# Source one-hots of a pair of edge chunks: one comparison of two bfloat16 tensors in place of two comparisons with a scalar

### Which function is being tuned?

```python
edge_index = jnp.stack([src, dst])          # 21250 edges
xn = _layernorm(x, axis=-1)
...
row, col = (edge_index[0], edge_index[1])
deg = jax.ops.segment_sum(ew, col_f, num_segments=n)
norm = dinv[row_f] * ew * dinv[col_f]
h = x @ W
msg = h[row_f] * norm[:, None]
out = jax.ops.segment_sum(msg, col_f, num_segments=n)
```

### Which lines change?

A bfloat16 copy of the source numbers, `srcb`, is made once ahead of the loop. In the loop the two comparisons of the bfloat16 iota with a float32 scalar for each partition become one comparison of 128x256 elements, in which both operands are bfloat16 tensors with broadcast views: the iota is repeated for the two chunks, and each source number along its 128 columns. The key one-hot stays as it is.

```diff
-                     ("iota_src", [P, P], BF16), ("iota_key", [P, T * WIN]),
+                     ("iota_src", [P, P], BF16), ("srcb", [P, CH], BF16), ("iota_key", [P, T * WIN]),
...
             def onehots(g):
                 slot_free(v, g)
-                for c in range(2):
-                    ins = v.tensor_scalar(onehot_[:, g % SLOTS, c, :], iota_src[:], srclo[:, 2 * g + c:2 * g + c + 1], None, ALU.is_equal)
-                ins.then_inc(S["oh_src"], 1)
+                v.tensor_tensor(onehot_[:, g % SLOTS], iota_src[:].rearrange("p (c n) -> p c n", c=1).broadcast_to([P, 2, P]),
+                                srcb[:, 2 * g:2 * g + 2].rearrange("p (c n) -> p c n", n=1).broadcast_to([P, 2, P]), ALU.is_equal).then_inc(S["oh_src"], 1)
                 v.tensor_scalar(roh(g, 1), iota_key[:], key[:, 2 * g + 1:2 * g + 2], None,
                                 ALU.is_equal).then_inc(S["oh_dve"], 1)
+
+            step(v.tensor_copy(srcb[:], srclo[:]))
```

More of the change, by code:

```diff
@@ L165, in build @@
                      ("res", [P, T, 2]), ("nmr2", [P, T])])
-        srclo, key, whl, iota_src, iota_key = (RE[n] for n in ("srclo", "key", "whl", "iota_src", "iota_key"))
+        srclo, key, whl, iota_src, iota_key, srcb = (RE[n] for n in ("srclo", "key", "whl", "iota_src", "iota_key", "srcb"))
         rest = RE["rest"]
```

### What does the profiler show before the change?

How to read it: one execution, slowest core, us unless ns; L and a number is a source line. 1 busy time by engine, 2 the same in 40 slices (tenths; PEclk the granted TensorE clock), 3 DMA queues, 4 the chain that set the end, 5 groups by cost and what they waited for, 6 DMA issues and landing times.

```text
span 587.8 us, 8713 instructions
## 1 busy us (share of the span) xinstructions
PE 551.5 (94%) x2921; PEld 451.3 (77%) x2921; DVE 466.7 (79%) x1049; ACT 320.8 (55%) x615; POOL 283.7 (48%) x317
## 2 busy tenths in 40 slices
PE   3888999999989999999999999999998999999997
PEld 2666888888878787888886766778876788788887
DVE  7978899989968688676998778668758786668985
ACT  6467889877855462213124765546455886423252
POOL 4664777777767414553843791002303673041562
PEclk9799999999989999999999999999999999999989
DMA  9400000000002021013004020000002000030004
GB/s 317 160 2 1 2 1 2 2 1 1 2 0 74 1 71 33 21 37 84 18 15 152 2 71 1 0 1 2 0 2 89 2 0 2 2 89 2 1 18 158
DMA packets 15079, 21.12 MB, mean 36 GB/s; under 512 B 3293, under 2 KB 6033, under 8 KB 15035
## 3 DMA queue, kind: packets, MB, share of 16 engines
q1 hardware_dynamic: 13674, 17.94, 9.6%
q10 hardware_dynamic: 1360, 2.62, 1.3%
HBM read 18.00 MB, written 2.56 MB: 35 GB/s over the span
## 4 chain that ended last, share of the span: by engine, by line
PE 66%; DVE 19%; issue 5%; ACT 5%; POOL 4%; DVEq 0%; POOLq 0%; ACTq 0%
PE p L2237 8%; PE p L2072 5%; PE pH L2088 5%; PE pQ L2088 4%; PE pQ L2357 4%; PE p L2357 4%; PE p L2088 4%; POOL qx L1209 2%; PE pH L2249 2%; DVE p L1512 2%; PE p L2322 2%; PE pH L2555 2%; PE pQ L2249 2%; PE pQ L2555 2%; POOL xT L1197 2%
## 5 line engine op out<-in xcount | busy, mean ns | idle before, releaser
L1028 POOL TENSOR_TENSOR Loh<-onehot,whl 128x512 fp32r<-128x512 bf16 x85 | 89.4, 1052 | 40.9 <-DVE onehot L1412 40.9
L2237 PE MATMUL p<-G,ATs 128*128 128x512 f32 x300 | 70.5, 391 | 0.0
L2237 PEld LDWEIGHTS p<-G,ATs 128*128 128x128 f32 x300 | 55.9, 188 | 11.6 <-issue 0.2
L2072 PEld LDWEIGHTS p<-Roh,Loh 128*128 128x128 f32 x340 | 50.5, 192 | 14.1 <-issue 6.6
L1412 DVE TENSOR_SCALAR onehot<-iota_src,srclo 128x128 bf16<-128x128 bf16 x170 | 57.5, 378 | 0.7 <-DVE flagint L1424 0.7
L2072 PE MATMUL p<-Roh,Loh 128*128 128x200 f32 x340 | 51.4, 274 | 2.8 <-DVE AT L1443 2.3
L2088 PE MATMUL pQ<-wsl,xT 128*128 128x512 f32 x168 | 49.2, 424 | 4.7 <-DVE xT L1316 2.6
L2088 PE MATMUL pH<-wsl,xT 128*128 128x512 f32 x168 | 47.8, 414 | 1.0 <-DVE xT L1316 1.0
L580 ACT ACTIVATE away<-iota_key,key 128x200 f32<-128x200 f32 x85 | 38.6, 454 | 13.6 <-PE p L2072 13.5
L1443 DVE TENSOR_TENSOR AT<-AT,p 128x200 f32 x85 | 30.1, 355 | 14.0 <-PE p L2072 12.5
L582 ACT ACTIVATE Roh<-away,onesf 128x200 fp32r<-128x200 f32 x85 | 39.4, 463 | 2.8
(11 more groups left out here) (659 smaller groups left out, 1445.7 us busy)
## 6 DMA issues: line engine op xcount, KB each, us to landing
xb<-in_x SPq DMA_DIRECT2D x9, 256.0 KB, 2.6
out<-nodes SPq DMA_DIRECT2D x9, 256.0 KB
raw<-in_L_mix_w_qkv SPq DMA_DIRECT2D x2, 1024.0 KB, 5.0
wraw<-in_L_mix_w_qkv ACTq DMA_DIRECT2D x2, 512.0 KB, 4.7
wraw<-in_L_mix_w_qkv ACTq DMA_DIRECT2D x1, 1024.0 KB, 8.7
nodes<-in_x SPq DMA_DIRECT2D x1, 1024.0 KB, 9.8
wraw<-in_L_mix_w_qkv SPq DMA_DIRECT2D x1, 1024.0 KB, 12.0
wraw<-in_L_gnn_W SPq DMA_DIRECT2D x1, 1024.0 KB, 14.2
```

What stands on the lines that cost most here:

```text
L1028: pool.tensor_tensor(Loh[:, g % SLOTS], o, w, ALU.mult).then_inc(S["oh_pool"], 1)
L2072: ins = pe.matmul(pW[g % 2][:, 0:T * WIN], Loh[:, g % SLOTS, c, part, :], roh(g, c), start=(c + part == 0), stop=(c + part == 2))
L2237: ins = pe.matmul(pG[u][:, :], ATs[:, u, x, s_, :], G[:, y, s_, :], start=(s_ + n == 0), stop=(s_ == T - 1 and n == 2))
```

### What were the times without the change?

| what | us |
|---|---|
| median of 3 runs | 589.72 |
| lowest, highest | 587.36, 590.27 |
| profiled execution, its own time | 589.59 |
| profiled execution, span | 587.8 |
| TensorE matmul busy | 551.5 (94%) |
| VectorE busy | 466.7 (79%) |
| ScalarE busy | 320.8 (55%) |
| GpSimd busy | 283.7 (48%) |

### What did the forecast say?

The prediction took TensorE to bound the stage from about 50 to 172 us. It subtracted 0.5 us at the key subtraction and 1 us of small waits from 589.7 us, giving 588.2 us, between 585.0 and 591.5.

### Did it help?

Run time went up by 0.62%.

| what | before | after |
|---|---|---|
| median of 20 runs, us | 587.75 | 591.71 |
| lowest to highest, us | 586.35 to 590.27 | 588.88 to 595.29 |
| profiled execution, its own time, us | 589.59 | 590.78 |
| profiled execution, span, us | 587.8 | 589.0 |
| VectorE busy, us | 466.7 | 472.0 |

The ratio of after to before is 1.0062, 95% interval 1.0049 to 1.0076: slower by 0.5 to 0.8%. Before is measured here with its first three runs, whose median was 589.72 us, and seventeen more.

The account below looks back on a forecast made before the run.

Parts of the forecast that it names:

- TensorE bounds this stage: Stage from about 50 to 172 us: TensorE busy for all of 15.00 us between 150 and 165 us, so little gain expected.
- 0.41 us, if no lock holds it: Source one-hots in the loop: estimated time of the new 256-element comparison, from a 200-element addition averaging 355 ns.
- the old pair's 0.76 us: Source one-hots in the loop: two old comparisons at their profiled average of 378 ns, 756 ns for a pair.
- the 29 us of VectorE time: Loop over 85 pairs: VectorE time the change would remove, about 0.3 us less for each pair.
- 0.5 us at the key subtraction: Before 172.71 us, where TensorE idled 2.04 us for the keys' low part: an earlier one-hot brings the subtraction forward 0.5 us.
- 1 us elsewhere: Small waits of TensorE for VectorE elsewhere: may give back 1 us.
- The other side that the prediction named: Loop: comparison and GpSimd multiplication exclude one another, 1.46 us a pair, kernel near 592.5 us; slower by over 0.5% had chance 0.16.

### Why was the prediction wrong?

The prediction was 588.2 us, between 585.0 and 591.5, a saving of 1.5 us from a median of 589.7 us over three runs. With twenty runs each, the kernel went from 587.75 to 591.71 us, ratio 1.0062 (1.0049 to 1.0076): it lost 4.0 us.

**The main cause** is the length of the comparison once it is released. VectorE compares to make the one-hots, and GpSimd multiplies them. A source comparison that starts while GpSimd multiplies ends only after the multiplication has ended (72 of 72 before, 73 of 74 after), and GpSimd's next multiplication needs that comparison. So what is left of the comparison after the release lies in full on a cycle of the two engines. It grew from 0.21 to 0.28 us, and the cycle from 1.35 to 1.42 us. For the 73 pairs that waited this would be 5 us; 2.55 us of it reached the end of the stage in the profiled executions. Six kernels that differ in how the comparison is made (in the first GpSimd also reads the one-hots at a stride of two, at no cost: 1055 ns) fall in one order (medians over the pairs that waited, and over the distances between multiplications, worked out from the start and length of each instruction in the traces):

| source comparison | left after the wait, us | period of the pairs, us | kernel, us |
|---|---|---|---|
| one of two tensors, no operand repeated innermost | 0.15 | 1.29 | 584.65 |
| two with a scalar (before) | 0.21 | 1.35 | 587.75 |
| two with a scalar, the cast added | 0.21 | 1.35 | 588.16 |
| one of two tensors (the change) | 0.28 | 1.42 | 591.71 |
| two with a scalar, four-byte iota | 0.28 | 1.41 | 592.13 |
| two of two tensors | 0.35 | 1.49 | 597.98 |

**"TensorE bounds this stage": right only in part.** Between 150 and 165 us TensorE was busy for all of 15.00 us before, but the cycle of VectorE and GpSimd had very little slack behind it: it ran at 1.35 us a pair in the stretches where the pairs waited, against 121.6 / 84 = 1.45 us on average. At 1.42 us TensorE was busy for 14.79 us of the same window, and the stage's closing reduction began at 183.20 us in place of 180.65. With GpSimd's multiplication halved (the low parts left out after the first four pairs) the old and the new comparison give 585.2 and 585.8 us, so the cycle, not VectorE's load by itself, carries the loss. These kernels also show that the 15.00 us of before was no limit: with the old comparison and half the multiplication TensorE did 96 matmuls in that window and not 93, and the closing reduction began 4.4 us earlier, of which a stretch at half clock explains at most 1.7. So the cycle already held the stage back before the change.

**"0.41 us, if no lock holds it": the estimate was right and the condition false.** This is the step that failed: the prediction set the new comparison's free time against the old pair's 0.76 us, which includes the old pair's wait. Their difference is 0.35 us a pair (the prediction rounds it to 0.3, though its 29 us uses 0.35). The free comparison takes 0.408 us, though in proportion to the 0.355 us for 200 elements it would be 0.45, and the prediction does not say how it came to 0.41. The free old pair takes 0.41 us as well. The prediction saw that the old pair seemed to wait for GpSimd (0.92 us, ending 0.21 us after the multiplication) and then took it that the new one would not, without a row that shows it: the row behind the 0.41 us was an addition with one operand in PSUM, which runs under a multiplication in its usual 0.36 us. The new comparison has two inputs from SBUF and waits just as the old pair did. Of the 29 us of VectorE time that should have gone, none went; the comparisons' busy time rose from 57.5 to 62.0 us. Halving GpSimd's multiplication, with the new comparison unchanged, took it to 40.9 us. The Trainium skill, "SBUF — State Buffer", section "Who interferes with whom", says that a VectorE instruction with two SBUF inputs contends with a GpSimd instruction that reads SBUF, and that copies, casts and operations with a scalar can do so in their two-port modes, the later one to issue being blocked until the other ends. By that rule both the old and the new form wait, and the traces agree: they end 0.21 and 0.28 us after the multiplication. No run here looks at the lock itself; shown is that the comparison ends after the multiplication and gets shorter with it.

**The sum: 0.5 us at the key subtraction and 1 us elsewhere, to be gained.** Neither gain came, and both terms had the wrong sign. The subtraction that makes the low part of the keys came at 174.43 us in place of 171.88. TensorE's wait for it grew from 2.04 to 2.31 us; the other 2.3 us had been lost before, over the whole stage.

**The other side that the prediction named** was this mechanism: comparison and multiplication excluding one another at 1.46 us a pair, 124 us for 85 pairs, the kernel near 592.5 us. Measured were 1.42 us, 123.9 us from the first multiplication's start to the last's, and 591.7 us. The price was 0.04 us too high: only 0.28 of the 0.41 us were left after the multiplication, so about 0.13 us passed before, while the 0.08 us from the comparison's end to the next multiplication's start was left out. That the total fits as well is partly luck, as 12 of the 85 comparisons did not wait and some distances between multiplications are longer. The mechanism was named, and slower by over 0.5% was given a chance of only 0.16.

**The rate.** The shortest comparison of 256 elements takes 0.408 us when each source number is repeated along the innermost axis, and 0.277 us when the two chunks lie innermost instead, with the same types and count. That 0.13 us decides the sign here: 591.71 against 584.65 us. The Trainium skill, "VectorE: DVE Perf Modes", section "What auto-detection actually checks", says that the engine takes its mode 2×_1P, two elements a cycle, if every tensor is 16-bit and has a step of one. By that rule the new layout needs 128 cycles fewer, which at the 0.96 GHz of the same page is 0.133 us, an estimate; the traces agree, with 0.131 us measured.

**What stays open.** In the two profiled executions the stage ended 2.55 us later, while the medians differ by 3.96 us. Single executions of the changed kernel range from 588.88 to 595.29 us, and no run here splits the remaining 1.4 us. Part of it goes with TensorE's clock. Executions of equal mean granted clock differ by 2.3 us at 0.994 (588.9 against 586.6 us), by 3.1 at 0.991 and by 3.9 at 0.988, and only 1 of 20 executions of the changed kernel had 0.994, where 6 of 18 of the kernel before had it. Whether the change brings the lower clock is not shown.

### What carries over to other kernels?

Where VectorE produces what GpSimd consumes and both read SBUF, look in the timeline at what each VectorE form does while GpSimd runs: if it ends only after GpSimd, the two are one serial cycle, and its period is the multiplication, plus what the comparison has left after its release, plus the start of the next multiplication (0.08 us here). Cost a replacement by that remainder and not by its free duration: the old pair and the new comparison both took 0.41 us free, but had 0.21 and 0.28 us left, and the kernel lost 0.6%. Two-byte types alone do not shorten a two-tensor operation; here the broadcast operand had to be laid out so that its innermost axis moved on.

### What did the runs show of the hardware?

- A VectorE comparison with a scalar, one tensor input from SBUF, waits for GpSimd both with a two-byte input (0.21 us left for the pair) and with a four-byte one (0.28 us left). Free, one of 128 elements takes 0.24 and 0.28 us.
- Two short comparisons in a row overlap by 0.08 us, whether they waited or not. The pair with a scalar has less left after its release (0.21 us; its first comparison ends 0.05 us after the multiplication) than one two-tensor comparison of the same 256 elements (0.28 us), though their free spans are the same 0.41 us.
- The wait goes the other way too. The one comparison of the changed kernel that started within 0.01 us of a multiplication's start took its free 0.42 us, and the multiplication took 1.33 us in place of 1.05.
- GpSimd's reading of two-byte elements at a stride of two cost nothing: 1055 ns against 1052 to 1055 ns without the stride.
- GpSimd's multiplication is not proportional to its elements: 0.63 us for 256 and 1.05 us for 512.
